# Counting scatter-adds moved up, lists loaded back to back, sums loaded two tiles at a time, and a wait for each final matmul

### Which function is being tuned?

```python
h = W.at[token_indices].add(delta)[x]
h = h + attn(layernorm(h))
x = layernorm(h).reshape(-1, 512)
scores = softmax(x @ gate_weight.T)
topk_w, topk_idx = top_k(scores, 8); topk_w /= sum(topk_w)
# rows sorted by expert:
g, u = ragged_dot(rows, w_gate), ragged_dot(rows, w_up)
out = ragged_dot(silu(g) * u, w_down)
h = h + sum(topk_w * out, over the 8 of a token)
```

### What was edited?

The two counting scatters move from behind the load of the lists to the wait for the last list entries. SyncE loads the other 15 chunks of the lists as soon as the first two have landed, and no longer after the gather of tile 1. The sums are loaded by DMAs of two tiles each, ceil(ntiles / 2) of them per sum (three here, so six tiles in place of five). TensorE waits, ahead of each final matmul, for the sum of the tile that this matmul reads, and no longer for all sums.

```diff
@@ SyncE
-            sp.wait_ge(xg_in[1], 16)
+            sp.wait_ge(lists_in, 16)
             sp.dma_start(lists[:, 2 * E:, :].rearrange("p (c e) t -> p c (e t)", e=E), list_rows[:, 2:, :]
                          ).then_inc(other_lists_in, 16)
...
+            tile_pairs = sp.value_load(ntile_pairs_i[0:1, 0:1], min_val=1, max_val=B // 2)
             hold(sp, y_psum, pairs * 2, held)
             hold(sp, y_added[0], pairs * 16 + 16, held)
-            with sp.Fori(0, ntiles) as n:
-                sp.dma_start(y_tiles[:, bass.ds(n, 1), :].rearrange("p o d -> p (o d)"), y_even[bass.ts(n, P), :]
-                             ).then_inc(y_in, 16)
+            with sp.Fori(0, tile_pairs) as n:
+                sp.dma_start(y_tiles[:, bass.ds(n * 2, 2), :], y_even[bass.ts(n, 2 * P), :]
+                             .rearrange("(t p) d -> p t d", p=P)).then_inc(y_in, 16)
             hold(sp, y_added[1], pairs * 16 + 16, held)
...
@@ GpSimd
                 lists_done(n)
+            pool.wait_ge(rows_cleared, 48)
...
+            for u in range(2):
+                scatter(u)
             hold(pool, list_ready, ntiles + 1, held)
             scatter_lists(range(TOPK))
             lists_done(ntiles)
...
             hold(pool, h2_stored, ntiles * 16 + 16, held)
-            pool.wait_ge(rows_cleared, 48)
...
-            for u in range(2):
-                scatter(u)
             for g in range(4):
@@ VectorE
+            step(ts(twice_pairs_i[:, :], skips[0:1, B - 1:B], 2.0, None, ALU.add))
...
+            step(ts(ntile_pairs_i[:, :], twice_pairs_i[:, :], 1, None, ALU.logical_shift_right))
...
-            hold(dve, y_in, ntiles * 32, held)
+            tile_pairs = dve.value_load(ntile_pairs_i[0:1, 0:1], min_val=1, max_val=B // 2)
+            hold(dve, y_in, tile_pairs * 32, held)
             with dve.Fori(0, ntiles) as n:
@@ TensorE
             keep_warm(bank[7], 6)
-            hold(pe, y_in, ntiles * 32, held)
-            hold(pe, y_summed, ntiles, held)
+            tile_pairs = pe.value_load(ntile_pairs_i[0:1, 0:1], min_val=1, max_val=B // 2)
+            hold(pe, y_in, tile_pairs * 32, held)
             for b in range(B):
                 tile = pe.value_load(tab_tile[0:1, b:b + 1], min_val=0, max_val=B - 1)
+                hold(pe, y_summed, tile + 1, held)
```

More of the change, by code:

```diff
@@ L135, in dedup_moe_lm_tower @@
         ntiles_i = sb("ntiles_i", [1, 1], I32)
+        ntile_pairs_i = sb("ntile_pairs_i", [1, 1], I32)
+        twice_pairs_i = sb("twice_pairs_i", [1, 1], I32)
         pick = sb("pick", [P, B, P], BF16)
@@ L412, in _ @@
             pairs = sp.value_load(tab_pairs[0:1, 0:1], min_val=1, max_val=PAIRS)
+            tile_pairs = sp.value_load(ntile_pairs_i[0:1, 0:1], min_val=1, max_val=B // 2)
             hold(sp, y_psum, pairs * 2, held)
             hold(sp, y_added[0], pairs * 16 + 16, held)
-            with sp.Fori(0, ntiles) as n:
-                sp.dma_start(y_tiles[:, bass.ds(n, 1), :].rearrange("p o d -> p (o d)"), y_even[bass.ts(n, P), :]
-                             ).then_inc(y_in, 16)
+            with sp.Fori(0, tile_pairs) as n:
+                sp.dma_start(y_tiles[:, bass.ds(n * 2, 2), :], y_even[bass.ts(n, 2 * P), :]
+                             .rearrange("(t p) d -> p t d", p=P)).then_inc(y_in, 16)
             hold(sp, y_added[1], pairs * 16 + 16, held)
-            with sp.Fori(0, ntiles) as n:
-                sp.dma_start(y_odd_tiles[:, bass.ds(n, 1), :].rearrange("p o d -> p (o d)"), y_odd[bass.ts(n, P), :]
-                             ).then_inc(y_in, 16)
+            with sp.Fori(0, tile_pairs) as n:
+                sp.dma_start(y_odd_tiles[:, bass.ds(n * 2, 2), :], y_odd[bass.ts(n, 2 * P), :]
+                             .rearrange("(t p) d -> p t d", p=P)).then_inc(y_in, 16)
             for b in range(B):
@@ L501, in _, with scatter @@
                 lists_done(n)
+            pool.wait_ge(rows_cleared, 48)
+            def scatter(u):
+                nc.gpsimd.indirect_dma_start(y_sums[u], bass.IndirectOffsetOnAxis(ap=sidx[u][:, 0:1], axis=0), y[u],
+                                             None, bounds_check=ROWS - 1, oob_is_err=False,
+                                             compute_op=ALU.add).then_inc(y_added[u], 16)
+            for u in range(2):
+                scatter(u)
             hold(pool, list_ready, ntiles + 1, held)
```

### What does the profiler show before the change?

One profiled execution on the slowest core, in us unless ns is written; L12 is line 12 of the kernel. 1 busy time (PEld: TensorE's weight loads), 2 busy tenths in 40 slices (PEclk: granted clock), 3 DMA queues, 4 the chain that ended last, 5 costly groups with the idle time before them and its releaser, 6 DMA issues.

```text
span 684.8 us, 10814 instructions
## 1 busy us (share of the span) xinstructions
PE 578.6 (84%) x2384; PEld 343.6 (50%) x2385; DVE 302.9 (44%) x931; ACT 165.6 (24%) x430; POOL 251.5 (37%) x228
## 2 busy tenths in 40 slices
PE   0589989998989915799889989998999999999668
PEld 0535757575766712455445545554545555555323
DVE  4746767585858572133333333333333333333213
ACT  0305354453626220111111111111111111111102
POOL 2020232405050626144444444544444444454400
PEclk9969998999999865899999999999999999999968
DMA  7102997000000001388888989999888999898256
GB/s 243 54 16 68 303 405 299 31 15 31 15 31 15 31 0 26 84 255 248 250 251 253 252 260 261 259 263 259 255 258 259 267 260 268 253 267 232 35 156 245
DMA packets 62426, 123.88 MB, mean 181 GB/s; under 512 B 16415, under 2 KB 20511, under 8 KB 62288
## 3 DMA queue, kind: packets, MB, share of 16 engines
q1 hardware_dynamic: 45408, 103.60, 46.8%
q0 software_dynamic: 17008, 20.16, 14.0%
HBM read 102.60 MB, written 37.86 MB: 205 GB/s over the span
## 4 chain that ended last, share of the span: by engine, by line
DMA 37%; issue 23%; PE 20%; DVE 10%; POOL 6%; POOLq 1%; DVEq 1%; SPq 1%; ACT 0%; ACTq 0%
DMA y_odd_rows<-wkv_nat,sidx 29%; PE bank L1224 4%; DMA wo_nat<-xn_rows,gidx 4%; PE bank L1247 4%; POOL expert_lists L483 3%; PE bank L1080 2%; PE bank L1262 2%; POOL wo_nat L517 2%; DVE ids_row_i L780 1%; DMA expert_lists<-list_rec,dest 1%; PE bank L1211 1%; POOL w_row L472 1%; DMA lists<-expert_lists 1%; PE bank L1169 1%; DMA train_i<-L_tok_token_indices_dram 1%
## 5 line engine op out<-in xcount | busy, mean ns | idle before, releaser
L1224 PE MATMUL bank<-room,wo_nat 128*128 x520 | 180.8, 491 | 2.5 <-SPq L394 1.5
L517 POOL DMA_INDIRECT wo_nat<-xn_rows,gidx x68 | 71.2, 1046 | 184.3 <-DVE wkv_nat L1003 170.4
L1247 PE MATMUL bank<-room,hidT 96*128 x256 | 122.2, 600 | 0.0
L1224 PEld LDWEIGHTS bank<-room,wo_nat 128*128 128x128 f32 x520 | 94.0, 191 | 55.8 <-issue 4.3
L973 DVE SCALAR_TENSOR_TENSOR hid<-bank,lists,silu 128x192 f32<-128x192 f32 x65 | 27.2, 418 | 152.3 <-ACT silu L641 151.7
L641 ACT ACTIVATE silu<-bank 128x192 f32<-128x192 f32 x65 | 21.5, 331 | 287.3 <-PE bank L1224 287.3
L483 POOL DMA_INDIRECT expert_lists<-list_rec,dest x48 | 55.0, 1146 | 41.9 <-DVE my_slot L831 29.7
L1247 PEld LDWEIGHTS bank<-room,hidT 96*128 96x128 f32 x256 | 44.7, 195 | 31.3 <-issue 31.3
L1211 PEld LDWEIGHTS bank<-ident,wo_nat 128*128 128x128 f32 x264 | 39.8, 206 | 35.6 <-DMA wo_nat<-xn_rows,gidx 28.8
L522 POOL DMA_INDIRECT y_even_rows<-wkv_nat,sidx x33 | 52.6, 1594 | 13.7 <-issue 10.3
L522 POOL DMA_INDIRECT y_odd_rows<-wkv_nat,sidx x33 | 52.5, 1591 | 10.7 <-issue 10.7
(11 more groups left out here) (235 smaller groups left out, 609.4 us busy)
## 6 DMA issues: line engine op xcount, KB each, us to landing
room<-in_L_ffn_w_gate_dram SPq DMA_DIRECT2D x64, 384.0 KB, 4.0
room<-in_L_ffn_w_up_dram SPq DMA_DIRECT2D x64, 384.0 KB, 5.3
room<-in_L_ffn_w_down_dram SPq DMA_DIRECT2D x64, 384.0 KB, 8.9
xn_rows<-zeros SPq DMA_DIRECT2D x1, 4096.0 KB, 24.4
y_even_rows<-zeros SPq DMA_DIRECT2D x1, 4096.0 KB, 34.7
y_odd_rows<-zeros SPq DMA_DIRECT2D x1, 4096.0 KB, 30.1
out_dram<-wq_nat SPq DMA_DIRECT2D x16, 256.0 KB, 2.0
y_even_rows<-h SPq DMA_DIRECT2D x5, 256.0 KB, 2.0
```

The source lines that it names most:

```text
L517: nc.gpsimd.indirect_dma_start(xg[u].rearrange("p a c -> p (a c)"), None, xn_dram, bass.IndirectOffsetOnAxis(ap=gidx[u][:, 0:1], axis=0), ...
L1224: last = mm(bank[2 + u][:, 0:2 * I], xgT[u][:, c, :], wgu[:, bass.ds(slot, 1), :, c * I:(c + 1) * I].rearrange("p o w i -> p (o w) i"), st ...
L1247: last = mm(bank[6 + u][:, :], hidT[u][:, c, :], wdn[:, bass.ds(slot, 1), c * D:(c + 1) * D].rearrange("p o n -> p (o n)"), start=(c == 0) ...
```

### What were the times without the change?

| | before |
|---|---|
| median of 3 runs | 688.63 us (682.19 to 690.63) |
| the profiled execution | 686.56 us, span 684.8 us |
| TensorE matmul busy | 578.6 us, 84% of the span |
| expert loop, 340 to 580 us: DMA busy share by stretches of 60 us | 0.87 to 0.92, 250 to 263 GB/s |
| granted TensorE clock, mean of the span | 0.945 |
| granted clock, 654.0 to 661.4 us | 0.57 |
| granted clock, 661.4 to 665.8 us | 1.00 |
| granted clock, 665.8 to 681.6 us (final matmuls) | 0.89 |

### What was predicted before the run?

The prediction took the expert loop to be bound by DMA and TensorE together. It took 5 us at the loop's start and 4 us at the end, 9 us in sum, off 688.63: 679.5 us, range 673 to 686.

### Faster or slower?

Faster: a run takes 1.1% less time than it did.

| | before | after |
|---|---|---|
| median of 20 runs each | 687.1 us (680.0 to 701.5) | 678.73 us (674.8 to 691.1) |
| ratio, 95% interval | | 0.9891 (0.9859 to 0.9923) |
| the profiled execution | 686.56 us, span 684.8 | 680.88 us, span 679.1 |
| granted TensorE clock, mean of the span | 0.945 | 0.947 |
| TensorE matmul busy | 578.6 us, 84% | 577.1 us, 85% |

The ratio is 7.5 us (5.3 to 9.7) of 687.1.

What follows compares the result with a forecast made beforehand.

Steps and rivals of the forecast that it cites:

- 5 us at the start of the expert loop: Start of the expert loop: idle TensorE time removed and a slow stretch after it sped up, counted as 5 us.
- 4 us at the end: Final matmuls: starting 3 us earlier, plus about 1 us from a clock near full, makes 4 us.
- The loop passes its start on: Expert loop: starting earlier, it should end earlier by as much, its weight loads being released by its own tiles.
- The idle 3.47 us at the start of the loop should go: Before the transposes of tile 2: loading the other lists ahead of the gathers removes TensorE's 3.47 us idle time.
- The clock comes back there: Four matmuls behind TensorE's gap, 3.62 us against 1.88 a tile later: about 1.7 us back if the clock holds.
- The counting scatters buy nothing: Start of the loop: no gain of their own, as warm-up matmuls keep TensorE busy until 273.51.
- The final matmuls begin 3 us earlier: End: waiting for one tile, not all five additions, lets them begin near 662.7 instead of 665.80, 3 us earlier.
- Their clock near full is worth about 1 us: Final matmuls: without the pause their clock of 0.89 could be near full, worth about 1 us of 15.69.
- Loads by two tiles count for nothing: Loads of the sums at the end: fewer issues but six tiles moved for five, counted as nothing.

### Why was the prediction right, and where its steps missed?

The forecast was 679.5 us, by 5 us at the start of the expert loop and 4 us at the end. The kernel takes 678.73 us, 7.5 us (5.3 to 9.7) less than before. That the time was met within 1 us is in part luck: the forecast took its 9 us off 688.63, the median of three runs, which lies 1.5 us above the median of twenty; and both of its terms were larger than what the traces show (2.9 to 4.0 us of the 5, 1.5 to 2.1 us of the 4), so that something that was not forecast makes up for them.

**Main cause.** The end of the change carries most of the measured gain. With the two parts at the end alone (loads by two tiles, a wait for each final matmul) the kernel took 5.7 us less (2.7 to 8.6; ratio 0.9917, 0.9874 to 0.9961); with the two parts at the start alone it took 0.5 us less (from 3.1 less to 1.9 more; ratio 0.9992, 0.9955 to 1.0028). Only a part of the 5.7 us is seen where it was made: the stage behind the loop, from its first warm-up matmul to the end of the span, went from 30.58 to 29.06 us in the profiled executions of the two kernels, from 30.58 to 29.27 with the end alone, and from 31.2 to 29.1 on average of the traces with the one end or the other. In the profiled pair the final matmuls begin 2.58 us earlier, counted from that warm-up, and take 1.09 us longer, which gives the 1.5 us. The start of the loop, from the first warm-up matmul ahead of it to the down-projection of the second tile, became shorter too, from 26.7 to 23.8 us on average and from 27.10 to 23.09 in the profiled pair; but the two kernels in which it was shortened with the old end kept (by 2.6 and 3.2 us in their traces) were not measurably faster.

**What stays open** is where the rest of the 5.7 us lies, and why. The loop itself, which nothing was meant to touch, took 350.7 us on average of three traces with the old end (the longest of them, 353.88, is of the kernel whose loop was delayed by extra warm-up matmuls) and 348.0 of six with the new one; the ranges overlap, and in the profiled pair the loop took the same (350.33 and 350.56 us), so a shorter loop is not shown. The stretch ahead of the loop differs by 4 us between traces whatever the edit (262.8 to 266.8 us), so one trace cannot place a few microseconds. The expert weights' transfers took 3.08 to 3.13 us of DMA time for each MB inside the loop with the new end, and 3.16 to 3.18 with the old one; but this does not follow the loop's length from trace to trace (3.10 us beside a loop of 350.65, 3.16 beside one of 347.97), and it may be an effect. The new end also allocates two more tensors ahead of the room that the weights are loaded into, which may move that room in SBUF; no run moved it alone, so this is a guess. Nor is it excluded that programs differ in their loop for no reason that is in the edit: the kernel before with its loop delayed by 9.5 us lost 14 (10 to 18).

**The loop passes its start on.** Right as far as a delay shows it: a loop that was started 9.5 us late by extra warm-up matmuls ended at least that late. For an early start it was not shown: with the two parts at the start alone that start came 2.6 us earlier in the trace and the time moved by -0.5 us (-3.1 to +1.9); with four warm-up matmuls put into the gap of the old kernel it came 3.2 us earlier and the time moved by -0.2 us (-3.7 to +3.2). Both intervals leave room for the whole of it, and neither shows any of it.

**The idle 3.47 us at the start of the loop should go.** Missed: 1.83 us of it stayed. The forecast had TensorE's gap end with the early load of the lists. That load no longer held anything, but the next gather started only 1.2 us earlier: VectorE copies its indices only behind the first gate product, which ends near 279.0 us. The step looked at what ended the wait and not at what would end it next.

**The clock comes back there.** Right in kind, unsure in size. Four warm-up matmuls put into the gap of the old kernel, with no data any earlier, shortened the start by 3.2 us, so the clock alone can give most of what is won here. In the changed kernel's first trace the gap gives 1.64 of the 4.01 us and the rest, 2.4 us, goes with the clock: the four matmul records behind the gap (the forecast's four matmuls) took 3.62 us at a granted clock of 0.50 before and 1.88 at 1.00 after. But the shorter gap does not always keep the clock: when the same kernel was run again these records took 3.33 us, and the start 23.82 in place of 23.09.

**The counting scatters buy nothing.** Right beside the list load: with the scatters put back the start stayed at 23.09 us. Not right by themselves: with the list load waiting again for the gather of tile 1 and the scatters early it was 24.83 in the one trace, 2.3 below the kernel before. The two parts free the same wait twice.

**The final matmuls begin 3 us earlier.** Nearly right: 2.58 us, counted from the warm-up. The first one follows the start of the first addition by 0.99 us, and the additions start 8.01 us after the warm-up in place of 7.50.

**Their clock near full is worth about 1 us.** Here the step failed. The clock was 1.00 from the first one on, and they took 16.78 us in place of 15.69. At full clock TensorE's queue sets the pace: it reads the tile table, waits and issues in turn, 1.03 us a matmul. With the reads moved to where TensorE stands idle, the same matmuls came 0.86 us apart and took 14.00 us; that kernel's time, 676.43 us, is not told apart from the changed one's. With the wait for a sum taken from eleven of the sixteen they took 15.74. So the reads, which stand in the kernel before too, take back about all of the 1 us that the clock should give (15.74 against 15.69), and the new waits cost about 1 us more (16.78 against 15.74). In the kernel before the first of the matmuls ran at a granted clock of 0.67 and the later ones 0.86 us apart, with the same reads in the queue. The reading that fits is that the queue runs ahead while the array is slow, so that the reads are not seen. The changed kernel with the scatters put back has both in one trace: its final matmuls began at 0.59 over the first 4 us, then came about 0.87 us apart, and from the tenth on 1.0 to 1.3. The Trainium skill, in DMA: Bandwidth & Descriptors, section Latency and other measured facts, gives about 600 ns as the floor of a `tensor_load`. No trace here times a table read by itself; the 0.7 us between the weight loads of two matmuls, in which a read and its waits lie, leaves room for such a floor.

**Loads by two tiles count for nothing.** Nearly right: three issues for five, 2.27 us on the queue of SyncE in place of 3.90, but the first addition came no earlier. It began 7.52 to 8.44 us after the warm-up in the six traces with the new loads (8.00 on average), and 7.18 to 7.96 in the three with the old ones (7.55): nothing won, about half a microsecond lost.

### What carries over to other kernels?

When a wait is removed, look for the wait that stands next behind it, and count only the distance between the two. A stage that runs at a low clock can hide the work of its engine's queue, as the final matmuls did here; before counting on a better clock, find the pace of the queue (register reads, waits, issue), and put reads that do not depend on the wait where the engine is idle. A gain of a few microseconds in a loop that scatters by as much needs its parts timed alone, since one trace of each kernel cannot say where it came from: here the profiled pair put 4.0 of its 5.7 us at the start of the loop, and the parts at the start, timed alone, gave 0.5 us.

### What did the hardware show that was not expected?

The clock behind a gap of the same length is not the same in each execution. TensorE's gap ahead of the transposes of tile 2 was 1.89 us with the counting scatters put back, and the clock held (the four matmul records behind the gap took 1.88 us). It was 1.89 us with the table reads moved ahead, and the clock fell (2.91 us); it was 1.88 us when the changed kernel was run again, and the clock fell as well (3.33 us). The full-clock and the half-clock times of these records, 1.88 at a granted clock of 1.00 and 3.62 at 0.50, fit the two levels, 2.4 and 1.2 GHz, that the Trainium skill names in TensorE: Matmul & The Clock Gate, section Part 1: The HAM clock gate.

A full clock shortened the final matmuls by little: with the scatters put back they began at a granted clock of 0.59 and took 17.2 us, and with all of them at 1.00 they took 16.78, 0.4 us less, where the same matmuls without the table reads between them took 14.00.
